# Splitting the softmax reciprocals of two attention layers into 112-column pieces

### What is the reference?

```python
x = x + tanh(g_xattn[0]) * L0_xattn(layernorm(x), ctx)   # 16 heads of 8, keys and values per head
x = x + tanh(g_ffn[0])   * L0_ffn(layernorm(x))          # 8 experts, top 2
x = x + tanh(g_xattn[1]) * L1_xattn(layernorm(x), ctx)   # 16 heads of 64, one shared key/value head
x = x + tanh(g_ffn[1])   * L1_ffn(layernorm(x))          # quantised linear, convolution
# inside each attention:
attn = softmax(q @ k.T);  out = attn @ v                 # 8 * 16 * 56 queries over 1500 keys
```

### Which lines change?

The reciprocals are cut into pieces of 112 columns, one in each of several slots ahead of that slot's maxima: in layer 0 shuffle in slot 1, two reciprocals in slots 2 and 3, product in slot 4; in layer 1 four reciprocals in slots 3 to 6 and the product in slot 6. The last step of layer 1 has four reciprocals and two products where it had two and two. Layer 0's maxima of the next step move from slots 0 and 3 to 12 into 0 and 2 to 11. In layer 1, 7 of a sequence's maxima are made two steps ahead (was 9), in slots 17 to 23, and 14 one step ahead, one a slot in 0 to 13; context products move from slots 6, 8, 10 to 8, 9, 11, transposes from 13, 15, 17 to 14, 16, 18, and R and S by one slot. VectorE's and ScalarE's casts keep their distance to the context products.

```diff
-SUMS_AT = (1, 2)
+SUMS_AT = 2
+SHUFFLED_AT, INVERTED_AT, SCALED_AT = 1, ((2, 3), (3, 4, 5, 6)), (4, 6)
...
-           BESIDE0 + spread("M", 1, placed(1, 0, 0, 1, 1, 1, 1, 1, 1, 1, 1, 1, 1), 10),
+           BESIDE0 + spread("M", 1, placed(1, 0, 1, 1, 1, 1, 1, 1, 1, 1, 1, 1), 10),
...
-BESIDE1 = spread("C", 2, (6, 8, 10)) + spread("T", 2, (13, 15, 17)) + [(19, "R", 0, 1), (20, "S", 0, 1)] + spread("M", 2, evenly(16, 23, 9))
+BESIDE1 = spread("C", 2, (8, 9, 11)) + spread("T", 2, (14, 16, 18)) + [(20, "R", 0, 1), (21, "S", 0, 1)] + spread("M", 2, evenly(17, 23, 7))
...
-           BESIDE1 + spread("M", 1, placed(1, 1, 0, 0, 0, 1, 1, 1, 1, 1, 1, 1, 1, 1, 1), 9),
-           BESIDE1 + spread("M", 1, placed(2, 2, 1, 1, 1, 1, 2, 1, 2, 1, 2, 1, 2, 1, 1)))
+           BESIDE1 + spread("M", 1, evenly(0, 13, 14), 7),
+           BESIDE1 + spread("M", 1, placed(2, 2, 1, 1, 1, 1, 2, 1, 2, 1, 2, 1, 2, 2)))
...
+            def invert0(b, part):
+
+                need(v, A0["sum_shuffled"], 2 * (b + 1))
+                cols = slice(part * 112, part * 112 + 112)
+                nc.vector.reciprocal(rsum[:, cols], rsum[:, cols]).then_inc(A0["sum_rec"], 1)
...
+            def invert(b, part):
+
+                need(v, A1["sums_mm"], b + 1)
+                cols = slice(part * 112, part * 112 + 112)
+                nc.vector.reciprocal(rsum[:, cols], bank[7][:, cols]).then_inc(A1["sum_rec"], 1)
+
+            def scale(b, par, first, end):
+
+                need(v, A1["sum_rec"], 4 * b + end)
+                need(v, A1["pv"], NT * (b + 1))
+                cols = slice(first * 112, end * 112)
+                nc.vector.tensor_tensor(O2[:, 2 * first:2 * end, bass.ds(b * S, S)],
...
-                    if p == SUMS_AT[L.n] and not (isinstance(s, int) and s == 0):
+                    if L.n == 0 and s > 0 and p == SHUFFLED_AT:
+                        shuffle0(s - 1, 1 - par)
...
+                    if s > 0 and p in INVERTED_AT[L.n]:
+                        (invert0, invert)[L.n](s - 1, INVERTED_AT[L.n].index(p))
+                    if s > 0 and p == SCALED_AT[L.n]:
                         if L.n == 0:
-                            normalise0(s - 1, 1 - par)
+                            scale0(s - 1, 1 - par)
                         else:
-                            normalise(A, L, s - 1, 1 - par)
...
                 elif kind in "CT":
-                    need(pe, A["sum_rec"], b - 2)
+                    need(pe, A["sum_rec"], 4 * (b - 2))
```

More of the change, by code:

```diff
@@ L728, in low_half, with shuffle0 @@
                     .then_inc(A1["klo_ready"], 1)
-            def normalise0(b, par):
+            def shuffle0(b, par):
                 A, acc = A0, acc_bank[par]
@@ L736, in normalise0 @@
                     nc.vector.stream_shuffle(rsum[:, lo:hi], acc[:, lo:hi], [row] * 32).then_inc(A["sum_shuffled"], 1)
-                need(v, A["sum_shuffled"], 2 * (b + 1))
-                nc.vector.reciprocal(rsum[:, 0:224], rsum[:, 0:224]).then_inc(A["sum_rec"], 1)
-                need(v, A["sum_rec"], b + 1)
+            def invert0(b, part):
+                need(v, A0["sum_shuffled"], 2 * (b + 1))
+                cols = slice(part * 112, part * 112 + 112)
+                nc.vector.reciprocal(rsum[:, cols], rsum[:, cols]).then_inc(A0["sum_rec"], 1)
@@ L740, in normalise0, with scale0 @@
+            def scale0(b, par):
+                A, acc = A0, acc_bank[par]
+                need(v, A["sum_rec"], 2 * (b + 1))
                 nc.vector.tensor_tensor(O2[:, 0:4, bass.ds(b * S, S)], acc[:, 0:224].rearrange("p (a q) -> p a q", q=S),
                                         rsum[:, 0:224].rearrange("p (a q) -> p a q", q=S), ALU.mult).then_inc(A["normed"], 1)
[L743 to L756, removed]
@@ new lines, in invert @@
+            def invert(b, part):
[7 more added lines that the diff above has]
+                nc.vector.tensor_tensor(O2[:, 2 * first:2 * end, bass.ds(b * S, S)],
+                                        acc_bank[par][:, cols].rearrange("p (a q) -> p a q", q=S),
+                                        rsum[:, cols].rearrange("p (a q) -> p a q", q=S), ALU.mult)\
+                    .then_inc(A1["normed"], 1)
@@ L830, in step @@
                 for p in range(NH2):
-                    if p == SUMS_AT[L.n] and not (isinstance(s, int) and s == 0):
+                    if L.n == 0 and s > 0 and p == SHUFFLED_AT:
+                        shuffle0(s - 1, 1 - par)
+                        if s == B - 1:
+                            output_weights()
+                    if s > 0 and p in INVERTED_AT[L.n]:
+                        (invert0, invert)[L.n](s - 1, INVERTED_AT[L.n].index(p))
+                    if s > 0 and p == SCALED_AT[L.n]:
                         if L.n == 0:
-                            normalise0(s - 1, 1 - par)
+                            scale0(s - 1, 1 - par)
                         else:
-                            normalise(A, L, s - 1, 1 - par)
-                        if L.n == 0 and isinstance(s, int) and s == B - 1:
-                            output_weights()
+                            scale(s - 1, 1 - par, 0, 4)
                     if L.n == 1 and p == 1 and s > 0:
@@ L887, in _ @@
                 step(A0, L0, s, s % 2)
-            normalise0(B - 1, 1)
+            shuffle0(B - 1, 1)
+            for part in range(2):
+                invert0(B - 1, part)
+            scale0(B - 1, 1)
             v.wait_ge(E["tanh_ready"], 1)
@@ L1015, in _ @@
             add_tile(nc.vector, v, A1, B - 1, 1, NT - 1)
-            normalise(A1, L1, B - 1, 1, OUT_PARTS)
+            for half in range(2):
+                for part in (2 * half, 2 * half + 1):
+                    invert(B - 1, part)
+                scale(B - 1, 1, 2 * half, 2 * half + 2)
             v.wait_ge(E["out1_done"], 1)
@@ L1417, in attend @@
                 for p in range(NH2):
-                    if L.n == 1 and p == SUMS_AT[1] and s > 0:
+                    if L.n == 1 and p == SUMS_AT and s > 0:
                         sums(s - 1, 1 - par)
```

### Where does the old version spend its time?

The page is one execution under the profiler, slowest core; times in us unless marked ns, Lnnn a source line. Parts: engine busy times, 40 slices in busy tenths (PEclk is TensorE's granted clock), DMA queues, the critical chain, the costliest instruction groups (busy, mean ns, idle before and its releaser), DMA issues.

```text
span 644.2 us, 11760 instructions
## 1 busy us (share of the span) xinstructions
PE 547.6 (85%) x4378; PEld 319.0 (50%) x4378; DVE 454.0 (70%) x969; ACT 311.2 (48%) x638; POOL 200.9 (31%) x232
## 2 busy tenths in 40 slices
PE   3769999999988938998697899999999999989463
PEld 1425576567657735777642434344444443336232
DVE  4877877876773684665476779897989887653455
ACT  2435776677667424541254354555545555532032
POOL 1300000000000422434101465665666566845100
PEclk9789999999999968999698999999999999989866
DMA  4431423564566232134100101010100000000000
GB/s 135 107 92 23 128 71 101 142 147 118 158 177 176 78 106 70 38 81 95 48 12 1 48 13 49 13 48 13 57 5 13 2 12 2 1 0 1 1 0 15
DMA packets 40480, 38.62 MB, mean 60 GB/s; under 512 B 16768, under 2 KB 32488, under 8 KB 40424
## 3 DMA queue, kind: packets, MB, share of 16 engines
q1 hardware_dynamic: 40424, 37.87, 22.3%
HBM read 26.42 MB, written 0.23 MB: 41 GB/s over the span
## 4 chain that ended last, share of the span: by engine, by line
PE 65%; DVE 23%; issue 7%; ACT 4%; POOL 1%; DVEq 0%; ACTq 0%; POOLq 0%
PE bank L1386 10%; PE bank L1319 9%; DVE mxc L712 7%; PE bank L1308 6%; PE bank L1374 6%; PE bank L1356 5%; PE bank L1523 4%; PE bank L1541 4%; PE bank L1351 4%; PE bank L1358 4%; PE bank L1301 2%; DVE rsum L738 2%; PE bank L1583 2%; ACT P L1141 2%; PE bank L1619 1%
## 5 line engine op out<-in xcount | busy, mean ns | idle before, releaser
L712 DVE TENSOR_REDUCE mxc<-bank 128x1 f32<-128x500 f32 x336 | 212.2, 672 | 69.8 <-PE bank L1319 68.7
L1141 ACT ACTIVATE P<-bank 125x448 f32<-125x448 f32 x240 | 123.2, 546 | 63.8 <-PE bank L1358 39.4
L390 POOL TENSOR_TENSOR partial<-w,partial 125x448 f32<-125x448 f32 x64 | 72.2, 1140 | 25.9 <-DVE partial L390 21.7
L390 POOL TENSOR_TENSOR partial<-P,partial 125x448 f32<-125x448 f32 x56 | 63.9, 1142 | 49.5 <-DVE partial L390 44.4
L608 POOL TENSOR_TENSOR MB<-mx,mmask 128x224 bf16<-128x224 f32 x16 | 9.9, 619 | 199.4 <-DVE mx L718 198.6
L1356 PE MATMUL bank<-QS,KS 128*128 128x448 bf16 x192 | 69.4, 361 | 1.6 <-ACT QB L1122 0.9
L1319 PE MATMUL bank<-KS,QS 128*128 128x500 bf16 x168 | 61.5, 380 | 10.6 <-DVE mxc L712 10.6
L1351 PE MATMUL bank<-QS,KS 128*128 128x224 bf16 x384 | 66.1, 263 | 3.3 <-ACT P L1141 1.4
L1358 PE MATMUL bank<-QB,KS 128*128 128x448 bf16 x192 | 68.6, 357 | 0.0
L1141 ACT ACTIVATE w<-bank 125x448 f32<-125x448 f32 x96 | 49.4, 546 | 33.3 <-PE bank L1358 32.8
L1351 PEld LDWEIGHTS bank<-QS,KS 128*128 128x128 bf16 x384 | 32.5, 99 | 28.0 <-ACT P L1141 10.0
(11 more groups left out here) (212 smaller groups left out, 917.0 us busy)
## 6 DMA issues: line engine op xcount, KB each, us to landing
xT<-in_ctxT SPq DMA_DIRECT2D x16, 750.0 KB, 4.3
KS<-halves SPq DMA_DIRECT2D x48, 93.8 KB, 2.4
KS<-partial SPq DMA_DIRECT2D x32, 93.8 KB, 2.2
ctxN<-in_ctx SPq DMA_DIRECT2D x4, 750.0 KB
QS<-in_ctx SPq DMA_DIRECT2D x4, 750.0 KB
w<-in_L_ffn_w SPq DMA_DIRECT2D x2, 1024.0 KB
KS<-O SPq DMA_DIRECT2D x16, 93.8 KB, 2.2
KS<-KS SPq DMA_DIRECT2D x8, 187.5 KB, 2.6
```

The lines of the kernel that those rows point to most:

```text
L390: unit.tensor_tensor(SP[:, half, :], a, other, ALU.add).then_inc(A[f"sum{half}"], 1)
L712: nc.vector.tensor_reduce(mxc[:, rt * NCH + j:rt * NCH + j + 1], bank[(c + par) % 2][:, 0:CH], AX.X, ALU.max)\
L1141: nc.scalar.activation(probabilities(L, k), score_bank[k % RING_S][0:KT, 0:HALF], ACT.Exp, scale=scale)\
```

### What were the times without the change?

| | |
|---|---|
| median of 3 runs | 646.0 us |
| profiled execution | 646.01 us, span 644.2 us |
| TensorE busy | 547.6 us (85%) |
| VectorE busy | 454.0 us (70%) |
| ScalarE busy | 311.2 us (48%) |
| chain that ended last | PE 65%, DVE 23%, issue 7%, ACT 4% |

### What was predicted before the run?

TensorE was taken to bound both attention layers. Some -1 us from seven layer 1 steps, about nothing a step in layer 0 and +0.4 us at the layer ends were summed to about -0.5 us: 645.5 us, range 640 to 650.

### Did it help?

The edit hardly moved the run time (+0.17%).

The changed kernel takes 646.97 us (median of 16 runs, 645.31 to 648.75) against 646.02 us for the kernel before (16 runs, 645.01 to 647.68). The ratio is 1.0017 with a 95% interval of 1.0009 to 1.0025: slower by about 1 us. The profiled execution took 646.68 us, with a span of 644.9 us against 644.2 us.

A forecast was written before the change was run, and what follows sets the result against it.

The forecast's parts named there:

- the net of -0.2 us a step in layer 1: Layer 1 steps: new waiting against lighter later slots, net -0.2 us a step, some -1 us in 7 steps.
- The term for the ends of the layers: Ends of both layers: two more fixed reciprocal costs and one, +0.4 us.
- 1.2 us of new waits: Layer 1, slots 5 to 8: maxima between the pieces make TensorE wait about 1.2 us more a step.
- the old waits of 1.4 us: Layer 1: with lighter slots from 14 on, most of TensorE's 1.4 us of idle a step should go.
- -0.1 to +0.1 us a step: Layer 0: slot 5's wait stays about as long, one maximum fewer is left for later; -0.1 to +0.1 us a step.
- the pieces and the maximum ahead of the wait in slot 5: Layer 0: two pieces and a maximum precede the maximum that releases slot 5, so its wait stays about as long.
- The forecast's strongest way to the slower side: Layer 1, slots 5 to 8: new waits not given back, 0.7 us a step, about 651 us; chance of slower 0.35.

The follow-up runs named there:

- putting three places right: Changed kernel with layer 0's maxima back in slots 0, 3 to 12 and layer 1's last two steps' reciprocals and product in slot 2: 638.50 us.

### Why was the prediction wrong?

The forecast was 645.5 us, 0.5 us faster; measured were 646.97 us, 1 us slower. The range of 640 to 650 us held it, but the sign was wrong. That the time stayed so near is luck: parts of about 5 us of either sign, which the forecast did not have, nearly cancel.

**The main cause: the last step of layer 1.** There the change puts the product that divides the step before by its row sums behind the ternary weights on VectorE (the rounding of the last block's quantised weights, about 4 us). The first gate product on TensorE (of the feed-forward block behind the attention) writes the PSUM bank that this product must read first, so TensorE stood still for 5.1 us (562.25 to 567.33 us) where it had waited 0.5 us, and the step grew from 37.8 to 41.0 us. With the pieces and the product of this one step put back ahead of the ternary weights, the changed kernel took 641.1 us in place of 647.0 us; with nothing but the reciprocal and product of this step made late, the kernel before took 651.0 us in place of 646.1 us. That is 5 to 6 us, and all else in the change together is worth 5.0 us the other way (646.1 to 641.1 us). In the profiles, 4.9 us apart, the mended step itself gives 4.8 us: 4.6 us less waiting ahead of the first gate and 1.5 us less busy time, less 1.2 us that a later gate product waits longer.

**The step of the prediction that failed** is the net of -0.2 us a step in layer 1, counted for seven steps alike. It was worked out from an ordinary step, whose slots 3 to 6 hold maxima and one sum of probabilities on VectorE. The last two of the seven are not ordinary: the forecast did not read what else the program puts into slot 3 of the last one, nor who waits for the product there, and they took 3.2 us and 1.7 us more in place of 0.2 us less. The rule was in the code that the change leaves alone: the gate waits for the result of the step before to be divided. The sum was also added up wrongly: seven times -0.2 is -1.4 us, not -1, which with the +0.4 us for the ends of the layers makes -1.0 us and not -0.5.

**The term for the ends of the layers** put +0.4 us on the fixed costs of three more reciprocals behind the last steps. They are not there: behind the last row sums of layer 1 the two reciprocals and two products took 3.87 us before, and four pieces and two products 3.89 us after. Two pieces back to back take 1.57 us and four 2.99 us, where single reciprocals of 224 and 448 columns took 1.55 and 2.96 us. The Trainium skill (VectorE: DVE Perf Modes, "The TRN2 errata") says of operations that read SBUF that many small tiles pay a fixed latency each. In these rows two pieces of layer 0, which read SBUF, take 0.02 us more than one reciprocal of both, and the measurement decides.

**The full steps of layer 1** came out near the forecast by number: a net of -0.2 us a step against 30.55 us before and 30.56 us after. The terms did not. 1.2 us of new waits were forecast among the pieces, and 0.7 us came (0.5 us for a maximum, 0.2 us for a reciprocal); the old waits of 1.4 us are gone, as forecast. What took that gain is a term that the forecast does not have: TensorE's busy time rose from 29.1 to 29.7 us a step, at the same products and full clock, and why stays open. The pieces are needed for the new slots and only for them: with one reciprocal in slot 2 and the new slots the kernel took 658.1 us (641.1 us with pieces, the last step mended in both); with the pieces and the old slots it took 649.4 us, with full steps of 31.0 us in place of 30.6 us.

**Two more steps of layer 1 differ.** The first step, in which there is no reciprocal, was left out of the sum: there the later context products and transposes win about 2 us (68.8 against 70.8 us from the end of the expert block to the first row sums, with one maximum moved besides). The last step but one was counted as an ordinary one, and lost 1.7 us (25.0 to 26.7 us), more by its two more maxima than by the pieces: it takes 26.1 us with the pieces put ahead of the maxima, and 24.9 us with pieces and the old slots. The first and the last but one cancel: with layer 0's part in both, the kernel takes 641.1 us with layer 1's part mended in the last step, and 641.4 us without any of it.

**Layer 0** was put at -0.1 to +0.1 us a step, and a step did become 0.1 us shorter (22.88 to 22.77 us), but as a whole its part alone is worth 4.7 us (646.1 to 641.4 us). The step hides two effects of different sign. The late product wins 0.47 us a step, with or without pieces (22.40 us with the product alone moved); the forecast named the pieces and the maximum ahead of the wait in slot 5, and not the product, which no longer stands there. The maxima moved up one slot lose 0.36 us of it, and then stand between the pieces. Another 1 us is in the last step of layer 0 (15.3 to 14.4 us), where the output weights are made earlier: TensorE's wait for them falls from 0.7 us to nothing. The other 3 us are no work that layer 0's part saves. 1.6 us lie in the last step of layer 1: the same products at a granted clock of 1.00 (2.4 GHz) where both profiles of the kernel before have 0.50 (1.2 GHz) for 3.4 us. 1.3 us lie behind it, where the same 92 recorded products keep TensorE busy for 17.5 us in place of 19.5 us. The Trainium skill (TensorE: Matmul & The Clock Gate, "What's actually happening") says that the chip sets TensorE's clock by how busy it has been. That agrees with the half clock behind the 5.1 us wait, while of two kernels with the same 1.5 us wait one kept the full clock. What decides that stays open.

**The forecast's strongest way to the slower side**, waits of the pieces that are not given back in the full steps and cost 0.7 us in each, did not happen: the full steps kept their length.

### What carries over to other kernels?

When work is moved to a later slot of an unrolled step, read the first and the last steps slot by slot, with all that only they hold, and list who waits for the moved result; a step that stands for all of them does not show it. An operation that nobody waits for soon (here a product of 0.4 us in layer 0) can go behind the one that frees a bank for TensorE, and that may be the whole gain of a larger rearrangement. When a change of many parts moves the time by 0.2%, time its parts alone: here layer 0's part was worth -4.7 us, layer 1's last step +5.8 us and the rest of layer 1's part nothing, and putting three places right gave 638.5 us. Then compare the stages that the kernels share: here the last step and the rest behind it took 83.5, 82.1 or 80.5 us for the same instructions, so that up to 3 us of such a difference are not the part that was changed.

### What was not expected of the hardware?

- Reciprocals of 112 columns, 0.85 us each alone, run back to back in the time of one large one: two in 1.57 us (one of 224: 1.55 us), four in 2.99 us (one of 448: 2.96 us). Run this way, they cost 6.6 to 7.0 ns a column at any of these sizes, so that the cut itself is nearly free and only what stands between the pieces counts.
- A wait of TensorE can cost more than its length. Behind the 5.1 us wait the granted clock was 0.50 for 3.4 us, and the step's products kept TensorE busy for 34.9 us, against 33.4 us with the wait mended; with one piece and dense maxima, the steps with a mean granted clock of 0.95 took 33.7 us where 32.0 us were taken at full clock.
